# DLRM tower on one core: POOL's three waits on gram products taken out, and TensorE's order of matmuls rewritten around them

## Chip, cores and metric

One NeuronCore of a Trainium2 chip. The metric is the device time of one execution in microseconds (us), lower is better.

## The reference

For a batch of 512 rows: 26 embedding rows of 128 floats are looked up, one from each of 26 tables; with the dense vector they make 27 vectors per batch row. All pairwise dot products of those 27 vectors (351 of them) and the dense vector go through a three-layer perceptron.

```python
e = jnp.stack([tbl_0[ids[:, 0]], ..., tbl_25[ids[:, 25]]], axis=1)      # 512 x 26 x 128
sd = jnp.einsum('bfd,bd->bf', e, dense)
ss = jnp.einsum('bfd,bgd->bfg', e, e)
z = jnp.concatenate([dense, sd, ss[:, iu, ju]], axis=1)                 # iu, ju: f < g
h = jnp.concatenate([z, dense], axis=1)
h = jnp.maximum(h @ W_top1 + b_top1, 0.0)                               # 607 -> 512
h = jnp.maximum(h @ W_top2 + b_top2, 0.0)                               # 512 -> 256
y = h @ W_top3                                                          # 256 -> 1
```

## The kernel before

The batch is cut into four tiles of 128 rows (t = 0 to 3). Each engine runs its own list of instructions in the order in which the code writes it; semaphores tie the lists together.

The twelve small tables are read whole and looked up by TensorE as one-hot products (`look_up`), in the first 57 us. The other fourteen tables are gathered by POOL: 56 indirect DMAs (14 fields by 4 tiles), each of which fetches 128 rows of 512 bytes into `got[:, t, k, :]`. In each tile the fields form four groups (4, 4, 3 and 3 fields). When a group has landed, `turn_group(t, i)` transposes its fields on TensorE into one of three PSUM banks (`turn_ps`), and ScalarE's `move_group(t, i)` copies the bank to `vecs`, which frees it.

When all of a tile's vectors lie in `vecs`, `gram(t, part, PARTS)` makes the 27 x 27 products of each batch row: one small matmul for each row, in 8 parts of 32 matmul records (the trace shows two records for each f32 matmul of this kind, 256 in a tile). They all write the same two PSUM banks (`gram_ps`), so the gram of tile t+1 waits until VectorE has turned tile t's out of them (`pair_products(t)`: two 32x32-block transposes into `zfull`, counted by `z_ready`). ScalarE (`near_pairs(t)`) and VectorE then pack the pairs, TensorE transposes them (`turn_pairs(t)`), VectorE copies them to `zt` (`zt_copy(t)`, counted by `zt_ready`).

The perceptron runs in three blocks g of 256, 128 and 128 batch rows: `layer1_dense(g, [n])` (one 128-column slice n of the first layer over the dense vector), `layer1_pairs(g)` (the same over the pairs; it needs `zt` of all tiles of the block), `layer2(g)`, `layer3(t)`. Block 0 covers tiles 0 and 1.

POOL's list has three waits: before gathers 39, 41 and 51 it waits for the gram of tile 0, 1 and 2.

```python
PAUSES = (39, 41, 51)
...
if t * len(GATHERED) + k in PAUSES:
    pool.wait_ge(gram_done, PAUSES.index(t * len(GATHERED) + k) + 1)
```

TensorE's order after the look-ups is written out by hand, one call a line; so is ScalarE's. The lines that the rows name: L263 gather, L304 copy of the last look-up, L309 `move_group`, L329 `near_pairs`, L512 `turn_group`, L524 `gram`, L534 `turn_pairs`, L541 `layer1_dense`, L548 `layer1_pairs`, L561 `layer2`, L569 `layer3`, L427 and L429 the two transposes.

Of the kernel before, what the change touches and what calls it, by code (L numbers as in the profile page):

```python
# [14 lines left out]
P = 128  # L15
# [5 lines left out]
H1, H2 = 512, 256  # L21
# [7 lines left out]
GATHERED = [f for f in range(FIELDS) if f not in ONEHOT]  # L29
GROUP = [4, 4, 3, 3]  # L30
GROUPS = len(GROUP)
# [24 lines left out]
MARKS = [[(c, [x for x, _ in q].index(c), [s for x, s in q if x == c][0], [x for x, _ in q].count(c))  # L56
          for c in sorted({x for x, _ in q})] for q in COLS]
TURN_BANKS = 3

PAUSES = (39, 41, 51)  # L60

PARTS = 8

# [11 lines left out]
ZCH = 3  # L75
# [5 lines left out]
NT1, NT2 = H1 // P, H2 // P  # L81
# [29 lines left out]
def dlrm_tower(nc, ids, ids_oh, dense_t, oh_tables, tables, w1_pairs, w1_dense, w2, w3, b1, b2, ident, rows, out):  # L111
    ctx = ExitStack()
    with ctx:  # L113
# [11 lines left out]
        ident_sb = sb("ident_sb", [P, P])  # L125
# [11 lines left out]
        zt = sb("zt", [ZK, ZCH, 2 * P])  # L137
        w1p_sb = sb("w1p_sb", [ZK, ZCH, H1])
# [116 lines left out]
        @block.gpsimd  # L255
        def _(pool):
            pool.wait_ge(ids_in, 16)
            for t in range(TILES):
                for i, k in ((i, k) for i in range(GROUPS) for k in range(GROUP_AT[i], GROUP_AT[i + 1])):
                    at = t * FIELDS + GATHERED[k]  # L260
                    if t * len(GATHERED) + k in PAUSES:
                        pool.wait_ge(gram_done, PAUSES.index(t * len(GATHERED) + k) + 1)
                    nc.gpsimd.indirect_dma_start(  # L263
                        out=got[:, t, k, :], out_offset=None, in_=tables[k],
                        in_offset=bass.IndirectOffsetOnAxis(ap=ids_sb[:, at:at + 1], axis=0),
                    ).then_inc(gathered[t][i], 16)

        @block.scalar
        def _(act):
# [37 lines left out]
            def move_group(t, i):  # L307
                act.wait_ge(turned, GROUPS * t + i + 1)
                nc.scalar.activation(  # L309
                    vecs[:, t * P:(t + 1) * P, GROUP_SLOT[i]:GROUP_SLOT[i] + GROUP[i]],  # L310
                    turn_ps[(GROUPS * t + i) % TURN_BANKS][:, 0:GROUP[i] * P].rearrange("d (s b) -> d b s", s=GROUP[i]),
                    ACT.Copy).then_inc(vecs_moved, 1)

            def relu_h1a(g):
                act.wait_ge(h1_done, 2 * g + 1)
                for n in range(NT1 // 2):
                    nc.scalar.activation(h1[:, n, PLACE[g]:PLACE[g] + SIZE[g]], h1_at[g][n], ACT.Relu, bias=b1_sb[:, n:n + 1]
                                         ).then_inc(h1a_ready, 1)
# [6 lines left out]
            def near_pairs(t):  # L325
                act.wait_ge(z_ready, 2 * t + 1)
                if t > 0:
                    act.wait_ge(zt_done, t)
                nc.scalar.activation(pairs[:, 0:NEAR, :], walk(0, NEAR), ACT.Copy).then_inc(near_ready, 1)  # L329
# [39 lines left out]
            move_group(1, 3)  # L369
            act.wait_ge(weights_in, 6 * 16)  # L370
            move_group(2, 0)
            near_pairs(0)
            move_group(2, 1)
            near_pairs(1)
            relu_h1a(0)
            move_group(2, 2)
            move_group(2, 3)
            relu_h2(0)
            move_group(3, 0)
            near_pairs(2)  # L380
            move_group(3, 1)
            relu_h1a(1)
            move_group(3, 2)
            move_group(3, 3)

            act.wait_ge(z_ready, 2 * (TILES - 1) + 1)
            act.wait_ge(zt_done, TILES - 1)
# [94 lines left out]
        def _(pe):  # L482
            def look_up(u):
# [19 lines left out]
                                            stop=(c == CHUNKS[SETS[u // 2][s]] - 1))  # L503
                last.then_inc(looked_up, 1)

            def turn_group(t, i):
                n = GROUPS * t + i
                pe.wait_ge(gathered[t][i], 16 * GROUP[i])
                if n >= TURN_BANKS:
                    pe.wait_ge(vecs_moved, n + 1 - TURN_BANKS)  # L510
                for k in range(GROUP[i]):
                    last = nc.tensor.transpose(turn_ps[n % TURN_BANKS][:, k * P:(k + 1) * P], got[:, t, GROUP_AT[i] + k, :],  # L512
                                               ident_sb[:])
                last.then_inc(turned, 1)

            def gram(t, part=0, parts=1):
                if part == 0:
                    pe.wait_ge(vecs_moved, GROUPS * t + GROUPS)
                    if t > 0:
                        pe.wait_ge(z_ready, 2 * t)  # L520
                for b in range(BLK * part // parts, BLK * (part + 1) // parts):
                    for j in range(QUADS):
                        v = vecs[:, t * P + BLK * j + b, 0:SLOTS]
                        last = nc.tensor.matmul(gram_ps[BLK * j:BLK * j + SLOTS, b, 0:SLOTS], v, v,  # L524
                                                start=True, stop=True)
                if part == parts - 1:
                    last.then_inc(gram_done, 1)

            def turn_pairs(t, c0=0):
                pe.wait_ge(near_ready, t + 1 if c0 == 0 else t + 2)  # L530
                for c in range(c0, ZCH):
                    if ZF * (c + 1) > NEAR >= ZF * c:
                        pe.wait_ge(pairs_ready, t + 1)
                    last = nc.tensor.transpose(zt_ps[0:ZK, c * P:(c + 1) * P],  # L534
                                               pairs[:, ZF * c:ZF * (c + 1), :].rearrange("b f s -> b (f s)"),
                                               ident_sb[:])
                last.then_inc(zt_done, 1)

            def layer1_dense(g, parts=range(NT1)):
                for n in parts:  # L540
                    nc.tensor.matmul(h1_at[g][n], w1d_sb[:, 0, n * P:(n + 1) * P], dense[:, FROM[g]:FROM[g] + SIZE[g]],  # L541
                                     start=(n % 2 == 0), stop=False, skip_group_check=True)

            def layer1_pairs(g, c0=0):
                pe.wait_ge(zt_ready, g + 2)
                for n in range(NT1):
                    for c in range(c0, ZCH):
                        last = nc.tensor.matmul(h1_at[g][n], w1p_sb[:, c, n * P:(n + 1) * P],  # L548
                                                zt[:, c, PLACE[g]:PLACE[g] + SIZE[g]],
                                                start=False, stop=(c == ZCH - 1), skip_group_check=True)  # L550
                    if n % 2 == 1:
                        last.then_inc(h1_done, 1)
# [44 lines left out]
            look_up(10)  # L597
            look_up(11)
            turn_group(1, 3)
            pe.wait_ge(fixed_ready, SET_COUNT)  # L600
            pe.wait_ge(dense_moved, 1)
            gram(0, 0, PARTS)
            pe.wait_ge(weights_in, 6 * 16)
            pe.wait_ge(w1_summed, 1)
            gram(0, 1, PARTS)
            pe.wait_ge(fixed_ready, SET_COUNT + 1)
            gram(0, 2, PARTS)
            layer1_dense(0, [0])
            gram(0, 3, PARTS)
            gram(0, 4, PARTS)  # L610
            gram(0, 5, PARTS)
            layer1_dense(0, [1])
            gram(0, 6, PARTS)
            gram(0, 7, PARTS)
            turn_group(2, 0)
            gram(1, 0, PARTS)
            gram(1, 1, PARTS)
            gram(1, 2, PARTS)
            turn_pairs(0)
            gram(1, 3, PARTS)  # L620
            gram(1, 4, PARTS)
            gram(1, 5, PARTS)
            layer1_dense(0, [2])
            gram(1, 6, PARTS)
            gram(1, 7, PARTS)
            layer1_dense(0, [3])
            turn_group(2, 1)
            pe.wait_ge(zt_ready, 1)
            turn_pairs(1)
            turn_group(2, 2)  # L630
            layer1_pairs(0)
            turn_group(2, 3)
            layer2(0)
            gram(2, 0, PARTS)
            gram(2, 1, PARTS)
# [1 line left out]
            pe.wait_ge(h2_far_ready, 1)  # L637
            layer1_dense(1, [0])
            gram(2, 2, PARTS)
            gram(2, 3, PARTS)  # L640
            layer1_dense(1, [1])
            gram(2, 4, PARTS)
            gram(2, 5, PARTS)
            layer1_dense(1, [2])
            gram(2, 6, PARTS)
            layer1_dense(1, [3])
            gram(2, 7, PARTS)
            turn_group(3, 0)
            layer3(0)
            layer3(1)  # L650
            turn_pairs(2)
            turn_group(3, 1)
            layer1_pairs(1)
            turn_group(3, 2)
            turn_group(3, 3)
            pe.wait_ge(vecs_moved, GROUPS * (TILES - 1) + 2)
            layer1_dense(2, [0])
            gram(3, 0, PARTS)
            gram(3, 1, PARTS)
            layer1_dense(2, [1])  # L660
            gram(3, 2, PARTS)
            gram(3, 3, PARTS)
            layer1_dense(2, [2])
            gram(3, 4, PARTS)
            gram(3, 5, PARTS)
            layer1_dense(2, [3])
            gram(3, 6, PARTS)
            gram(3, 7, PARTS)
            layer2(1)
# [54 lines left out]
```

## Time and profile before

| | |
|---|---|
| median of 3 runs | 120.85 us (119.97 to 121.12) |
| the profiled execution, its own time | 118.62 us |
| its span (first to last instruction) | 116.4 us |
| mean granted TensorE clock | 0.968 of 2.4 GHz |
| busy: TensorE matmul, weight load | 101.0 us, 81.6 us |
| busy: VectorE, ScalarE, POOL | 58.5, 55.8, 61.9 us |
| instructions | 3272, of which TensorE 2928 |

Times in the rows are from the start of the span. The profiled execution is 2.2 us longer than its span, for what lies around it. TensorE has two rows, PE for matmuls and PEld for the weight loads that go with them, which overlap.

### The profile page before, as it was taken

What the parts mean: (1) busy time and instruction counts of PE and PEld (TensorE: products, weight loads), DVE (VectorE), ACT (ScalarE), POOL (GpSimd) and SP (SyncE); (2) the same over time, 40 slices, a digit from 0 to 9 for tenths busy, and PEclk for the clock granted to TensorE, in tenths of its full rate; (3) what the DMA queues carried; (4) which work ended last, traced back from release to release, by engine and by line L of the source; (5) the groups of instructions that cost most, each with busy time, mean ns of one, the idle gap of its engine ahead of it and who ended that gap; (6) DMA issues with size and microseconds to landing.
All of it is one profiled execution on the core that took longest, in us unless ns stands there. A gap on an engine that the chain in (4) does not pass through costs nothing.

```text
span 116.4 us, 3272 instructions
## 1 busy us (share of the span) xinstructions
PE 101.0 (87%) x1464; PEld 81.6 (70%) x1464; DVE 58.5 (50%) x83; ACT 55.8 (48%) x73; POOL 61.9 (53%) x60
## 2 busy tenths in 40 slices
PE   4999999999999999999995459599996895859980
PEld 2368888888888888788773447388874784758980
DVE  1399998899779979892003311700210612007220
ACT  4139999976999999990311100304300332103210
POOL 0777787878777877787752300776710663000000
PEclk9999999999999999999999557999999999999998
DMA  2979968576787499931120200121210021000000
GB/s 60 272 297 365 303 197 269 201 233 190 200 322 229 128 365 273 325 89 45 45 65 8 51 6 0 42 54 45 59 37 6 23 51 45 6 0 6 0 0 1
DMA packets 6111, 14.29 MB, mean 123 GB/s; under 512 B 2141, under 2 KB 2269, under 8 KB 6098
## 3 DMA queue, kind: packets, MB, share of 16 engines
q1 hardware_dynamic: 4162, 10.41, 28.1%
q0 software_dynamic: 1792, 3.67, 11.2%
q8 instruction: 11, 0.18, 0.7%
q10 hardware_dynamic: 144, 0.01, 0.1%
q14 instruction: 2, 0.02, 0.0%
HBM read 14.09 MB, written 0.00 MB: 121 GB/s over the span
## 4 chain that ended last, share of the span: by engine, by line
PE 65%; issue 14%; POOL 11%; DVE 3%; DMA 2%; POOLq 1%; ACT 1%
POOL got L263 11%; PE h_ps L497 10%; PE h_ps L501 10%; PE gram_ps L497 10%; PE gram_ps L501 10%; PE gram_ps L524 8%; PE turn_ps L577 5%; PE turn_ps L512 3%; DMA got<-tbl,ids_sb 2%; PE h_ps L541 2%; PE turn_ps L561 2%; PE turn_ps L548 2%; PE zt_ps L534 1%; PE turn_ps L541 1%; POOLq L113 1%
## 5 line engine op out<-in xcount | busy, mean ns | idle before, releaser
L263 POOL DMA_INDIRECT got<-tbl,ids_sb x56 | 61.7, 1102 | 34.8 <-PE gram_ps L524 16.5
L412 DVE TENSOR_SCALAR onehot<-ids_bc,rows_sb 128x1024 fp32r<-128x1024 int16 (+1 forms) x42 | 29.0, 750 | 5.7 <-DMA ids_bc<-ids_oh 3.5
L309 ACT ACTIVATE vecs<-turn_ps 128x512 f32<-128x512 f32 (+1 forms) x16 | 8.7, 544 | 28.5 <-PE turn_ps L512 28.5
L524 PE MATMUL gram_ps<-vecs 128*27 128x27 f32 x1024 | 13.3, 199 | 7.1 <-issue 5.3
L524 PEld LDWEIGHTS gram_ps<-vecs 128*27 128x27 f32 x1024 | 11.2, 111 | 10.8 <-issue 7.4
L414 DVE TENSOR_TENSOR lo<-raw,hi 128x1024 fp32r<-128x1024 f32 (+2 forms) x12 | 15.4, 1287 | 1.3 <-ACT hi L283 1.3
L497 PE MATMUL gram_ps<-onehot,hi 128*128 128x512 f32 x50 | 13.2, 407 | 0.0
L497 PE MATMUL h_ps<-onehot,hi 128*128 128x512 f32 x52 | 13.1, 396 | 0.0
L283 ACT ACTIVATE hi<-raw 128x1024 fp32r<-128x1024 f32 (+2 forms) x11 | 12.3, 1115 | 1.3 <-DMA raw<-oh 1.3
L501 PE MATMUL h_ps<-onehot,lo 128*128 128x512 f32 x52 | 12.8, 389 | 0.0
L501 PE MATMUL gram_ps<-onehot,lo 128*128 128x512 f32 x50 | 12.3, 390 | 0.0
L427 DVE STREAM_TRANSPOSE zfull<-gram_ps 128x864 f32<-128x864 f32 x3 | 3.2, 1083 | 17.5 <-PE gram_ps L524 17.5
L298 ACT ACTIVATE onehot<-dist,rows_sb 128x1024 fp32r<-128x1024 f32 x10 | 11.5, 1154 | 0.3
L295 ACT ACTIVATE dist<-ids_bc,rows_sb 128x1024 f32<-128x1024 int16 x10 | 11.5, 1145 | 0.0
L501 PEld LDWEIGHTS h_ps<-onehot,lo 128*128 128x128 f32 x52 | 9.8, 188 | 2.0
L497 PEld LDWEIGHTS h_ps<-onehot,hi 128*128 128x128 f32 x52 | 9.5, 188 | 1.9
L501 PEld LDWEIGHTS gram_ps<-onehot,lo 128*128 128x128 f32 x50 | 9.4, 188 | 2.0
L497 PEld LDWEIGHTS gram_ps<-onehot,hi 128*128 128x128 f32 x50 | 9.1, 188 | 2.2 <-issue 0.5
L512 PE MATMUL turn_ps<-ident_sb,got 128*128 128x128 f32 x56 | 8.9, 276 | 1.2 <-DMA got<-tbl,ids_sb 1.2
L548 PE MATMUL h_ps<-zt,w1p_sb 117*128 117x256 f32 (+1 forms) x48 | 8.4, 331 | 0.5 <-DVE zt L441 0.5
L512 PEld LDWEIGHTS turn_ps<-ident_sb,got 128*128 128x128 f32 x56 | 6.7, 140 | 3.0 <-DMA got<-tbl,ids_sb 1.8
L548 PEld LDWEIGHTS h_ps<-zt,w1p_sb 117*128 117x128 f32 x48 | 7.2, 191 | 1.6 <-DVE zt L441 1.0
(51 smaller groups left out, 77.3 us busy)
## 6 DMA issues: line engine op xcount, KB each, us to landing
raw<-oh SPq DMA_DIRECT2D x7, 512.0 KB, 4.8
ids_bc<-ids_oh SPq DMA_DIRECT2D x6, 256.0 KB, 5.0
raw<-oh SPq DMA_DIRECT2D x2, 640.0 KB, 4.1
raw<-oh SPq DMA_DIRECT2D x2, 576.0 KB, 3.9
got<-tbl,ids_sb POOLq DMA_INDIRECT x56, 3.6
w1p_sb<-w_pairs SPq DMA_DIRECT2D x1, 702.0 KB
raw<-oh SPq DMA_DIRECT2D x2, 256.0 KB, 4.1
w1d_sb<-w_dense SPq DMA_DIRECT2D x1, 512.0 KB
```

The costliest lines, as they stand in the source:

```text
L263: nc.gpsimd.indirect_dma_start(out=got[:, t, k, :], out_offset=None, in_=tables[k], in_offset=bass.IndirectOffsetOnAxis(ap=ids_sb[:, at:at ...
L283: nc.scalar.activation(hi[:, u % 2, 0:width(u)], raw[:, u % RAWS, 0:width(u)], ACT.Copy).then_inc(hi_ready, 1)
L295: nc.scalar.activation(far, row_numbers, ACT.Square, bias=rows_sb[:, ROW_COLS + c:ROW_COLS + c + 1]).then_inc(dist_ready, 1)
L298: nc.scalar.activation(there, far, ACT.Relu, bias=rows_sb[:, 2 * ROW_COLS:], scale=-1.0).then_inc(oh_act, 1)
L309: nc.scalar.activation(vecs[:, t * P:(t + 1) * P, GROUP_SLOT[i]:GROUP_SLOT[i] + GROUP[i]], turn_ps[(GROUPS * t + i) % TURN_BANKS][:, 0:GRO ...
L412: nc.vector.tensor_scalar(there, row_numbers, rows_sb[:, c:c + 1], None, ALU.is_equal).then_inc(oh_dve, 1)
L414: nc.vector.tensor_tensor(lo[:, u % 2, 0:width(u)], raw[:, u % RAWS, 0:width(u)], hi[:, u % 2, 0:width(u)], ALU.subtract).then_inc(lo_read ...
L497: nc.tensor.matmul(banks[:, s, :], hi[:, u % 2, q * DIM:(q + 1) * DIM], onehot[:, u % 2, q * BATCH:(q + 1) * BATCH], start=(c == 0), stop= ...
L501: last = nc.tensor.matmul(banks[:, s, :], lo[:, u % 2, q * DIM:(q + 1) * DIM], onehot[:, u % 2, q * BATCH:(q + 1) * BATCH], start=False, s ...
L512: last = nc.tensor.transpose(turn_ps[n % TURN_BANKS][:, k * P:(k + 1) * P], got[:, t, GROUP_AT[i] + k, :], ident_sb[:])
L524: last = nc.tensor.matmul(gram_ps[BLK * j:BLK * j + SLOTS, b, 0:SLOTS], v, v, start=True, stop=True)
L548: last = nc.tensor.matmul(h1_at[g][n], w1p_sb[:, c, n * P:(n + 1) * P], zt[:, c, PLACE[g]:PLACE[g] + SIZE[g]], start=False, stop=(c == ZCH ...
```

## The change

POOL's three waits go: gathers 39 to 55, the last seventeen, follow each other as the first 39 do. TensorE's order is rewritten:

- `turn_group(2, 0)` goes ahead of gram 0, `turn_group(2, 1)` into it, `turn_group(2, 2)` behind it; all four slices of `layer1_dense(0)` lie in or right behind gram 0.
- `layer1_pairs(0)`, 24 records of 256 columns between gram 1 and gram 2, becomes `layer1_pairs_of_tile`: tile 0's half (24 records of 128 columns) is spread through gram 1, tile 1's half stays between the grams.
- `layer1_pairs(1)` is spread through gram 3, and `layer3(0)`, `layer3(1)` go into gram 2.
- `keep_busy` is called four times where TensorE would wait: one matmul of 256 columns whose result nobody reads.

ScalarE's order of moves follows it. The diff:

```diff
-PAUSES = (39, 41, 51)
...
-                    if t * len(GATHERED) + k in PAUSES:
-                        pool.wait_ge(gram_done, PAUSES.index(t * len(GATHERED) + k) + 1)
...
             move_group(2, 0)
+            move_group(2, 1)
             near_pairs(0)
-            move_group(2, 1)
+            move_group(2, 2)
             near_pairs(1)
+            move_group(2, 3)
             relu_h1a(0)
-            move_group(2, 2)
-            move_group(2, 3)
             relu_h2(0)
             move_group(3, 0)
             near_pairs(2)
             move_group(3, 1)
-            relu_h1a(1)
             move_group(3, 2)
             move_group(3, 3)
+            relu_h1a(1)
...
+            def keep_busy(bank, moved):
+
+                pe.wait_ge(vecs_moved, moved)
+                nc.tensor.matmul(turn_ps[bank][:, 0:H2], ident_sb[:], w2_sb[:, 0, :], start=True, stop=True)
...
+            def layer1_pairs_of_tile(t, parts=range(NT1)):
+                pe.wait_ge(zt_ready, t + 1)
+                for n in parts:
+                    for c in range(ZCH):
+                        last = nc.tensor.matmul(h1_at[0][n][:, t * P:(t + 1) * P], w1p_sb[:, c, n * P:(n + 1) * P],
+                                                zt[:, c, t * P:(t + 1) * P],
+                                                start=False, stop=(c == ZCH - 1), skip_group_check=True)
+                    if t == 1 and n % 2 == 1:
+                        last.then_inc(h1_done, 1)
...
             turn_group(1, 3)
+            turn_group(2, 0)
             pe.wait_ge(fixed_ready, SET_COUNT)
             pe.wait_ge(dense_moved, 1)
             gram(0, 0, PARTS)
+            gram(0, 1, PARTS)
             pe.wait_ge(weights_in, 6 * 16)
             pe.wait_ge(w1_summed, 1)
-            gram(0, 1, PARTS)
             pe.wait_ge(fixed_ready, SET_COUNT + 1)
+            layer1_dense(0, [0])
             gram(0, 2, PARTS)
-            layer1_dense(0, [0])
             gram(0, 3, PARTS)
+            layer1_dense(0, [1])
             gram(0, 4, PARTS)
             gram(0, 5, PARTS)
-            layer1_dense(0, [1])
+            layer1_dense(0, [2])
             gram(0, 6, PARTS)
+            turn_group(2, 1)
             gram(0, 7, PARTS)
-            turn_group(2, 0)
+            layer1_dense(0, [3])
+            turn_group(2, 2)
+            keep_busy(2, 2 * GROUPS + 1)
             gram(1, 0, PARTS)
             gram(1, 1, PARTS)
+            turn_pairs(0)
             gram(1, 2, PARTS)
-            turn_pairs(0)
             gram(1, 3, PARTS)
             gram(1, 4, PARTS)
+            layer1_pairs_of_tile(0, [0])
             gram(1, 5, PARTS)
-            layer1_dense(0, [2])
+            layer1_pairs_of_tile(0, [1])
             gram(1, 6, PARTS)
+            layer1_pairs_of_tile(0, [2])
             gram(1, 7, PARTS)
-            layer1_dense(0, [3])
-            turn_group(2, 1)
-            pe.wait_ge(zt_ready, 1)
+            layer1_pairs_of_tile(0, [3])
+            turn_group(2, 3)
+            keep_busy(0, 2 * GROUPS + 2)
+            keep_busy(0, 2 * GROUPS + 2)
             turn_pairs(1)
-            turn_group(2, 2)
-            layer1_pairs(0)
-            turn_group(2, 3)
+            keep_busy(0, 2 * GROUPS + 2)
+            layer1_pairs_of_tile(1)
             layer2(0)
             gram(2, 0, PARTS)
...
             gram(2, 2, PARTS)
+            layer1_dense(1, [1])
             gram(2, 3, PARTS)
-            layer1_dense(1, [1])
+            layer3(0)
             gram(2, 4, PARTS)
+            layer1_dense(1, [2])
             gram(2, 5, PARTS)
-            layer1_dense(1, [2])
+            layer3(1)
             gram(2, 6, PARTS)
             layer1_dense(1, [3])
             gram(2, 7, PARTS)
             turn_group(3, 0)
-            layer3(0)
-            layer3(1)
+            turn_group(3, 1)
+            turn_group(3, 2)
             turn_pairs(2)
-            turn_group(3, 1)
-            layer1_pairs(1)
-            turn_group(3, 2)
             turn_group(3, 3)
             pe.wait_ge(vecs_moved, GROUPS * (TILES - 1) + 2)
             layer1_dense(2, [0])
+            layer1_pairs(1, parts=[0])
             gram(3, 0, PARTS)
             gram(3, 1, PARTS)
             layer1_dense(2, [1])
+            layer1_pairs(1, parts=[1])
             gram(3, 2, PARTS)
...
             layer1_dense(2, [3])
+            layer1_pairs(1, parts=[3])
             gram(3, 6, PARTS)
             gram(3, 7, PARTS)
             layer2(1)
```

## Rows read from the trace of the kernel before

**Rows 1.** The page, the chain that ended last, by engine: shares of the span.

```profile
PE 65%; issue 14%; POOL 11%; DVE 3%; DMA 2%; POOLq 1%; ACT 1%
```

**Rows 2.** Busy time by stretch, cut at each gram's start and end; its columns head it.

```profile
core 0: us, PE busy (x) PEld busy (x) DVE busy (x) ACT busy (x) POOL busy (x), PEclk, DMA share, GB/s
57.63:62.79 5.16, 4.37 (x261) 3.32 (x261) 0.00 (x0) 1.09 (x2) 2.01 (x3) 1.00 0.18 41
62.79:64.67 1.88, 0.65 (x13) 0.44 (x5) 1.70 (x3) 1.04 (x2) 1.19 (x2) 0.96 0.00 0
64.67:72.28 7.61, 5.38 (x262) 4.41 (x262) 0.89 (x2) 0.00 (x0) 0.69 (x1) 0.56 0.09 22
72.28:84.96 12.68, 11.18 (x63) 9.27 (x56) 3.46 (x6) 3.18 (x7) 9.43 (x10) 1.00 0.19 48
84.96:90.66 5.70, 4.58 (x265) 3.76 (x264) 0.48 (x1) 0.00 (x0) 0.00 (x0) 1.00 0.08 17
90.66:99.69 9.03, 6.78 (x62) 5.83 (x51) 3.19 (x6) 3.31 (x7) 4.71 (x5) 1.00 0.15 38
99.69:104.96 5.27, 4.09 (x262) 3.50 (x263) 0.00 (x0) 0.00 (x0) 0.00 (x0) 1.00 0.02 3
104.96:116.40 11.44, 8.02 (x72) 7.68 (x67) 3.73 (x9) 2.33 (x8) 0.00 (x0) 0.97 0.01 2
57.63:104.96 47.33, 37.02 (x1157) 30.53 (x1158) 9.71 (x17) 8.62 (x18) 18.04 (x20) 0.93 0.12 30
64.40:71.20 6.80, 4.30 (x196) 3.80 (x197) 1.13 (x3) 0.17 (x1) 0.94 (x1) 0.51 0.10 24
```

**Rows 3.** Waits of PE from 57.6 to 105 us: total, times, longest.

```profile
PE gram_ps L524 <- issue: 5.3, 4, 2.2
```

**Rows 4.** Timeline of POOL: start, duration, what, [idle before and its releaser].

```profile
59.31 0.94 POOL L263 DMA_INDIRECT got<-tbl,ids_sb  x1 [0.30 <-issue]
...
72.63 0.94 POOL L263 DMA_INDIRECT got<-tbl,ids_sb  x1 [7.27 <-PE gram_ps L524]
...
96.06 0.94 POOL L263 DMA_INDIRECT got<-tbl,ids_sb  x1 [0.30 <-issue]
```

**Rows 5.** The chain that ended last, in order of time: start, duration, what.

```profile
30.79 0.33 PE turn_ps L512 x3
...
60.68 0.63 PE h_ps L541 x2
...
66.00 2.23 issue
...
70.72 0.96 PE h_ps L541 x2
...
96.06 2.46 DMA got<-tbl,ids_sb
...
103.33 1.18 issue
```

**Rows 6.** Timeline of PE from 72 us on.

```profile
74.59 0.56 PE L534 MATMUL zt_ps<-ident_sb,pairs 128*117 128x128 f32 x3 [1.18 <-ACT pairs L329]
...
75.79 5.45 PE L548 MATMUL h_ps<-zt,w1p_sb 117*128 117x256 f32 x24 [0.32 <-DVE zt L441]
...
81.41 3.62 PE L561 MATMUL h_ps<-h,w_sb 128*128 128x256 f32 x16
...
91.16 0.95 PE L569 MATMUL zt_ps<-w_sb,dist 128*128 128x1 f32 x8
...
94.07 2.94 PE L548 MATMUL h_ps<-zt,w1p_sb 117*128 117x128 f32 x24 [0.21 <-DVE zt L441]
```

**Rows 7.** DMA queue of instructions (packets, MB, share), and two short stretches (columns as above).

```profile
q8 instruction: 11, 0.18, 0.7%
...
65.40:65.80 0.40, 0.40 (x48) 0.40 (x39) 0.00 (x0) 0.00 (x0) 0.00 (x0) 0.50 0.18 41
...
101.60:102.00 0.40, 0.40 (x19) 0.28 (x23) 0.00 (x0) 0.00 (x0) 0.00 (x0) 1.00 0.20 41
```

More of the change, by code:

```diff
@@ L542, in layer1_dense, with layer1_pairs @@
                                      start=(n % 2 == 0), stop=False, skip_group_check=True)
-            def layer1_pairs(g, c0=0):
+            def layer1_pairs_of_tile(t, parts=range(NT1)):
[7 more added lines that the diff above has]
+                        last.then_inc(h1_done, 1)
+            def layer1_pairs(g, c0=0, parts=range(NT1)):
                 pe.wait_ge(zt_ready, g + 2)
-                for n in range(NT1):
+                for n in parts:
                     for c in range(c0, ZCH):
@@ L663, in _ @@
             layer1_dense(2, [2])
+            layer1_pairs(1, parts=[2])
             gram(3, 4, PARTS)
```

## The prediction

> **What bounds the kernel now.** I read the chain that ended last first, then the busy time by stretch, then the waits and the lines in order of time around each gap. Up to 57.6 us the look-ups run, nearly all TensorE, and the change touches none of that but one `turn_group`. From there on the chain names POOL (11% of the span), DMA and "issue" (14%) beside TensorE's 65% [rows 1]: the gathers of tiles 2 and 3 start again only when gram 1 has ended, at 72.63, the last is issued at 96.06 and takes 2.46 us to land, and then come the last `turn_group`, its move, and gram 3 [rows 4, 5]. So by the chain POOL's waits bound the kernel. The stretches say something less simple: from 57.63 to 104.96, 47.33 us, TensorE was busy for 37.02, and idle for 10.3 us [rows 2]. It was nearly the bound itself, since the stretch of the ten unbroken gathers, 72.28 to 84.96, has it busy for 11.18 of 12.68. The idle time by stretch is 0.8 in gram 0, 1.2 between grams 0 and 1, 2.2 in gram 1, 1.5 before gram 2, 1.1 in gram 2, 2.3 before gram 3, 1.2 in gram 3 [rows 2]. Only the 2.3 is the gathers' in the end. What stands inside the grams, 5.3 us in four pieces with the longest 2.2, was released by nothing that the profile shows ("issue") [rows 3]. Beyond that the granted clock was 0.51 from 64.40 to 71.20 [rows 2], the 1.2 GHz level, after a stretch in which TensorE had been busy for 0.65 of 1.88 us.
>
> **The stalls inside the grams.** The queue of instructions moved 0.18 MB in 11 packets, for TensorE's 2928 instructions: 16 KB a packet, 64 bytes an instruction, hence about 256 instructions, 128 matmuls with their loads, in one fetch [rows 7]. A gram has 256 records, so two fetches fall due in each. One was moved at 65.4 to 65.8 and gram 1, stalled since 66.00, went on at 68.23; one at 101.6 to 102.0 and gram 3, stalled since 103.33, went on at 104.51 [rows 5, 7]: about 2.5 us from the transfer to the first instruction of it in both, and I estimate one more us from the call to the transfer. My rule: TensorE must spend about 3.4 us on 128 records, or it waits for the rest. A bare gram spends 1.5 us on them (its 256 records take 4.37 us with two `layer1_dense` slices of 0.63 each [rows 2, 5], so 3.1 us or less by themselves). The change puts longer matmuls between the parts, so a block lasts longer. It doesn't remove the fetches.
>
> The Trainium skill, Runtime: NRT & Kernel Launch, section "Instruction fetch mechanics", has the same blocks of 16 KiB and 256 instructions, and says that crossing one is mostly hidden, because the sequencer dispatches more slowly than the fetches fill. The trace disagrees with the hiding: four pieces of idle time and 5.3 us.
>
> **Part by part.** Shift is the new time of an event less the old. Durations at full clock: `layer1_dense` slice of 256 columns 0.63 (0.96 at the lower clock), `turn_group` 0.33 for three fields, so 0.44 for four [rows 5]; 24 records of 256 columns 5.45, of 128 columns 2.94, so 0.23 and 0.12 each; the eight of `layer3` 0.95, `layer2(0)` 3.62 [rows 6].
>
> POOL. Gathers 39 to 55 follow at 1.25 us each (0.94 and 0.30 idle) after the one at 59.31 [rows 4]: 41 starts at 63.1, 45 at 68.1, 55 at 79.3 + 1.25 = 80.6, landed by 83.1 with the 2.46 of [rows 5]. Tile 2's last group lands near 65.5 and is wanted near 73, tile 3's last near 83 and wanted near 91: no gather is waited for any more, with about 8 us in hand. If VectorE slowed them, that is where it would have to show; it hardly works then.
>
> Gram 0. It starts 0.27 later, for `turn_group(2, 0)` (0.44, less the 0.17 that TensorE idled there). Inside, 4.37 of work gains a dense slice (0.63) and `turn_group(2, 1)` (0.44), for 5.44. The stall of 0.8: the block is 1.07 longer less than that, so between 0 and 0.7 stays; I take 0.3. End 63.6 (was 62.79).
>
> Gap to gram 1. It is VectorE's: from gram 0's end to gram 1's start 1.88, both before and after [rows 2]; the last dense slice, `turn_group(2, 2)` and `keep_busy` (0.63 + 0.33 + 0.46, two records of 256 columns) lie in it and cost nothing; the cover left is 0.46. ScalarE's `near_pairs(0)` now stands behind `move_group(2, 1)`, which is turned 0.8 us before VectorE is done with the first transpose, so it doesn't wait. Gram 1 starts at 65.5 (was 64.67).
>
> Gram 1. 5.38 of work was 1.1 too long by the low clock (a dense slice 0.96 for 0.63, the same ratio on three transposes, and a tenth to a fifth on 192 small records), so 4.3. It loses a dense slice, gains three slices of tile 0's pairs (18 records by 0.12, 2.2): 5.9. Stalls: the second block due in it lasts 2.7 us by the order, so 0.7. The first is the open one. Before, it cost 2.2 (66.00 to 68.23), and its fetch was moved only at 65.4, 0.8 us after gram 1's wait had ended, as if the call had stood behind that wait [rows 5, 7]. By my count of the order its block now has 48 records ahead of that wait instead of 35, and lasts 4 us in all. From below: nothing, if the call goes out at once; from above 2.1, if it again goes out at the wait's end. The other blocks' calls waited for nothing, so I take nothing. With the clock at its full level, gram 1 ends at 65.5 + 6.6 = 72.1 (was 72.28).
>
> Between grams 1 and 2. Slice 3 of the pairs 0.73, `turn_group(2, 3)` 0.33, two `keep_busy` 0.9: to 74.1. `turn_pairs(1)` is held by the transposes and copies as before, its last record ended 2.9 us after gram 1 (72.28 to 75.15, [rows 2, 6]), less the 0.2 that stood for ScalarE's `move_group(2, 0)`; so 74.8, `keep_busy` inside the copy of `zt`, pairs of tile 1 from 75.4 by 2.94, `layer2(0)` 3.62: 81.9 (was 84.96). The stretch falls from 12.68 to 9.8, most of it as 5.45 becomes 2.94 there.
>
> Gram 2. 4.58 and `layer3` 0.95 is 5.5, with two blocks of 2.8 and 3.1 us, so stalls of 0.6 and 0.3 (1.12 before): 6.4, ends 88.3 (was 90.66).
>
> Between grams 2 and 3. Three `turn_group`s 1.2, then `turn_pairs(2)` waits for its copies, 2.6 us after gram 2's end as above, the last `turn_group` 0.33, a dense slice 0.4, a slice of pairs 0.73: 4.2 to 4.5 instead of 9.03, since layer 3, three quarters of the pairs and the gathers' wait are no longer in it. Gram 3 starts at 92.7 (was 99.69).
>
> Gram 3. 4.09 and three slices of pairs 2.2: 6.3, and 0.7 to 0.9 of stall (a block of 2.5 us by the order; 1.18 before): 7.1, ends at 99.8 (was 104.96). The tail of 11.44 is the same chain.
>
> Sum: 0.8 + 0 - 1.0 - 2.9 + 0.7 - 4.6 + 1.8 = -5.2 from gram 0's end to gram 3's, counted with its late start. TensorE's starts after a wait run slower than these sums (37.02 of busy time before, 36 by the same durations with 1.1 for the clock), so I give 0.6 back: 4.6 less. Profiled execution: 118.62 - 4.6 = 114.0. It stood 1.9% below the median of the runs; the same ratio gives 120.85 x 114.0 / 118.62 = 116.2.
>
> What speaks against taking the waits away: seventeen gathers of 64 KB now run during grams 0 and 1, and the Trainium skill, Trainium Kernel Development and Optimization, section "Key Constraints", says that all queues run on the same 16 DMA engines and interleave. In the rows the fetch at 65.4 stood alone at 41 GB/s, 16 KB in 0.4 us. By the rows a gather keeps its 64 KB in the engines for well under its 1.25 us, so a fetch behind one is late by at most 0.8; over the three blocks due from 60 to 72 us that is 2.4 at worst, in the range.
>
> **Rivals.** (a) The first fetch of gram 1 goes out behind the wait again: 2.1 later, all of it on TensorE's path, 2.5 gained: 118.3. The row of 66.00 speaks for it, the 48 records ahead of the wait against. (b) Nothing is left of the stalls, since the block before already lies far enough ahead: 2.7 more gained, 113.5. This is the Trainium skill's rule of hidden fetches. Against it stand [rows 3] and blocks that are still under 3.4 us. (c) No change: (a), and the clock falls after the gap before gram 1 and stays at 0.5 for 7 us as before; on gram 1's 5.9 of work, now richer in long matmuls, that costs 3 (0.96 for 0.63 on those): 4.6 - 2.1 - 3.0 = -0.5, 121.4. TensorE is idle for about 0.5 of 1.88 in that gap now, against 1.2, which speaks against it. (d) Slower: the clock falls there and comes back only after `layer2(0)`. Gram 1 costs 3, and the pairs and `layer2(0)` behind it, 6.6 at full level, cost another 6 to 7: 4.6 - 9.5 = -4.9, 125.8. The change is a loss from the point at which the low stretch lasts beyond about 76 us. Against it: from 72.28 on, the clock was full through gaps as long as those that remain. (e) The change does nothing for the reason that the chain was POOL's and something else of POOL's remains: the gathers land about 8 us early, so I give it nothing of its own.
>
> **How the numbers follow.** Forecast 0.60, (a) 0.19, (b) 0.08, (c) 0.07, (d) 0.06. Range: from (b) up to beyond (a), with half a us more of stalls: 113.8 to 119.3. A difference of 1%, 1.2 us, is about what a measurement of this kernel can tell from none. Faster by more: forecast, (a), (b) less the edge of (a): 0.84; within 1%: 0.09; slower: 0.07.
>
> **What would show it.** Right: gathers to 80.6 us without a gap; no wait of TensorE on `got` after 57 us; granted clock full from 57 us on; gram 3 ended near 99.8; "issue" ahead of the gram's records 2 to 3 us instead of 5.3; gram 2 starting near 82. Wrong: a fall of the granted clock between 64 and 82; "issue" of 2 us right after gram 1's start; or a fetch moved in the same stretch as two gathers and late by more than 0.8. The median's 1.9% above the profiled execution is the number that I can explain least.

## The result, and the profile after

The changed kernel takes 113.8 us in the median of 10 runs (112.28 to 114.78), the kernel before, run beside it, 120.61 (118.54 to 122.8): ratio 0.9474, 95% interval 0.9395 to 0.9553. Every ratio here is taken from the fast runs alone, those within 1.5% of the fastest of their kernel, so it can differ a little from that of the two medians. A second series, against 118.8 us of the kernel before, gave 0.9459 (0.9407 to 0.9512). The profiled execution took 113.3 us, 5.3 less than that of before.

The page's chain, by engine, has no POOL in it any more:

```profile
PE 86%; DVE 6%; issue 4%; ACT 1%
```

The stretches of [rows 2], cut again at each gram's start and end (same columns; busy time of PE first):

```profile
58.29:64.79 6.50, 5.97 (x268) 4.35 (x268) 0.00 (x0) 1.89 (x4) 4.78 (x6) 1.00 0.22 56
64.79:66.65 1.86, 1.19 (x8) 0.71 (x7) 1.69 (x3) 0.69 (x3) 1.55 (x2) 1.00 0.30 71
66.65:73.12 6.47, 6.35 (x277) 5.41 (x277) 0.90 (x2) 0.29 (x1) 4.95 (x6) 1.00 0.23 55
73.12:82.88 9.76, 9.49 (x71) 7.93 (x59) 3.46 (x6) 2.21 (x5) 6.69 (x8) 1.00 0.24 55
82.88:88.81 5.93, 5.77 (x273) 4.86 (x272) 0.48 (x1) 0.00 (x0) 0.00 (x0) 1.00 0.02 4
88.81:93.07 4.26, 3.70 (x36) 2.95 (x26) 2.59 (x4) 2.43 (x5) 0.00 (x0) 1.00 0.02 4
93.07:99.83 6.76, 6.20 (x282) 5.50 (x281) 0.56 (x2) 0.62 (x2) 0.00 (x0) 1.00 0.02 5
99.83:111.10 11.27, 8.02 (x74) 7.68 (x67) 3.78 (x10) 2.32 (x8) 0.00 (x0) 0.94 0.01 2
58.29:99.83 41.54, 38.67 (x1187) 31.71 (x1186) 9.69 (x17) 8.14 (x18) 17.97 (x19) 1.00 0.15 35
```

From gram 0's start to gram 3's end it is 41.54 us instead of 47.33. TensorE does 1.65 us more (38.67 against 37.02, of which I had estimated 1.1 to be due to the low clock), and its idle time falls from 10.3 to 2.9. Gram 0 itself starts 0.66 later, 0.4 of it from the warm-up matmuls (6.61 us, before 6.19), which the change doesn't touch. The granted clock is 1.00 in every stretch but the tail, where [rows 2] had 0.56 in gram 1.

PE's waits from 57 to 102 us (total, times, longest), against 5.3 us of "issue" in [rows 3]:

```profile
PE gram_ps L525 <- issue: 0.7, 2, 0.5
PE gram_ps L525 <- DVE zfull L425: 0.7, 1, 0.7
PE h_ps L559 <- issue: 0.6, 1, 0.6
PE zt_ps L535 <- ACT pairs L325: 0.4, 1, 0.4
PE h_ps L549 <- DVE zt L437: 0.2, 1, 0.2
```

The 0.6 ahead of the pairs is of the same kind, so 1.3 us of stalls are left. No wait on `got` is. POOL's last gather, 96.06 in [rows 4]:

```profile
81.00 0.95 POOL L259 DMA_INDIRECT got<-tbl,ids_sb  x1 [0.30 <-issue]
```

### The profile page after: what moved, and what is told of

Read it like the earlier page. It is cut to its first block, busy times and chain, and to the rows that moved or that the text cites. A ratio compares the mean times of both kernels' runs of the same rounds, so it can differ in the third digit from the quotient of the medians.

```text
span 111.1 us, 3335 instructions
## 1 busy us (share of the span) xinstructions
PE 103.5 (93%) x1496; PEld 83.4 (75%) x1496; DVE 58.4 (53%) x83; ACT 55.6 (50%) x73; POOL 62.4 (56%) x60
## 3 DMA queue, kind: packets, MB, share of 16 engines
q0 software_dynamic: 1792, 3.67, 11.9%
## 4 chain that ended last, share of the span: by engine, by line
PE 86%; DVE 6%; issue 4%; ACT 1%
PE gram_ps L525 11%; PE h_ps L493 11%; PE h_ps L497 11%; PE gram_ps L493 10%; PE gram_ps L497 10%; PE turn_ps L588 6%; PE h_ps L549 5%; PE turn_ps L513 4%; PE h_ps L542 3%; PE h_ps L572 3%; PE h_ps L559 3%; DVE zfull L423 2%; PE zt_ps L535 2%; PE turn_ps L572 2%; PE zt_ps L580 2%
## 5 line engine op out<-in xcount | busy, mean ns | idle before, releaser
L525 PEld LDWEIGHTS gram_ps<-vecs 128*27 128x27 f32 x1024 | 10.7, 104 | 5.6 <-issue 3.8
L513 PE MATMUL turn_ps<-ident_sb,got 128*128 128x128 f32 x56 | 8.4, 275 | 0.0
L588 PE MATMUL turn_ps<-h 128*128 128x512 f32 x8 | 6.6, 1002 | 1.5 <-DVE h L397 1.5
L549 PE MATMUL h_ps<-zt,w1p_sb 117*128 117x128 f32 x48 | 6.7, 286 | 0.2 <-DVE zt L437 0.2
```

The costliest lines, as they stand in the source:

```text
L549: last = nc.tensor.matmul(h1_at[0][n][:, t * P:(t + 1) * P], w1p_sb[:, c, n * P:(n + 1) * P], zt[:, c, t * P:(t + 1) * P], start=False, st ...
L588: nc.tensor.matmul(turn_ps[2][:], h1[:, 0, 0:P], h1[:, 0:2, :].rearrange("p n b -> p (n b)"), start=True, stop=True)
```

## The experiments

Each ratio is to the kernel before, run in the same series on the same chip. PE timelines have the columns of [rows 6]. The profiled executions differ by up to 1.8 us in when gram 0 starts, for reasons outside the edits (the warm-up, and in some a wait for a gather in the look-ups: 1.55 us in that of experiment 1), so I compare them from gram 0's start: to the end it is 58.8 us in the kernel before and 52.8 in the changed one.

**1. The waits out, nothing else.**

```diff
-PAUSES = (39, 41, 51)
...
-                    if t * len(GATHERED) + k in PAUSES:
-                        pool.wait_ge(gram_done, PAUSES.index(t * len(GATHERED) + k) + 1)
```

> The kernel before with POOL's three waits taken out and nothing else. My theory (TensorE was nearly the bound already, the gathers' own share was the 2.3 us of idle time ahead of gram 3): gathers end near 81 us, the idle time on got goes, the stalls inside the grams and the lower clock stay, the span falls by 1.5 to 2.5 us, ratio 0.98 to 0.99. Rival (the chain was right, POOL's waits bound the kernel): most of the change's 5.3 us, ratio 0.955 or below. Second rival (the waits kept gathers off the fetches): stalls inside the grams grow by 1 us or more and the ratio is 1.0 or above.

Measured: 118.28 us, 0.9946 (0.9906 to 0.9985). The wait on `got` ahead of gram 3 is gone, three of the four stalls stay (3.8 of 5.3 us), and the one in gram 1 is nearly whole:

```profile
PE gram_ps L521 <- issue: 3.8, 3, 1.8
...
69.32 0.24 PE L521 MATMUL gram_ps<-vecs 128*27 128x27 f32 x4 [1.78 <-issue]
```

In the profile, gram 0's start to the end of the span falls by 2.4 us (116.4 - 57.63 = 58.8 to 115.7 - 59.33 = 56.4), as expected. Over the runs it is 0.5%, less than the 1 to 2% expected: the profiled execution had a mean clock of 0.985, most of the others 0.956 to 0.971, and it flatters the kernel. Both rivals fall: POOL's waits didn't bound the kernel by themselves, and without them the stalls didn't grow. The page's chain had named POOL, since it follows one thread, and TensorE ran beside it all but full.

**2. The order without the waits' removal.**

```diff
+PAUSES = (39, 41, 51)
...
+                    if t * len(GATHERED) + k in PAUSES:
+                        pool.wait_ge(gram_done, PAUSES.index(t * len(GATHERED) + k) + 1)
```

> The changed kernel with POOL's three waits put back before gathers 39, 41 and 51. My theory: the new order alone needs the gathers early: tile 2's last group is wanted near 74 us and lands near 77, tile 3's last gathers start again at gram 2's end, 89, and land near 97.5, so gram 3 starts near 98 instead of 93; span 115 to 116, ratio 0.98 to 0.99, and the two parts together give more than their sum. Rival (the order is what brought the gain): within 1 us of the changed kernel, ratio 0.95.

Measured: 121.12 us, 1.0127 (1.0035 to 1.0218), span 118.9. That the new order alone doesn't bring the gain held; that it would still be 1 to 2% faster did not, it is slower, and the span 3 us longer than I expected. The new order turns each group as early as it can, and now stood waiting for it at three places, and with the last two the clock fell (0.5 from 96.4 to 103.2 us).

```profile
PE turn_ps L517 <- DMA got<-tbl,ids_sb: 7.8, 3, 3.0
...
76.54 0.55 PE L517 MATMUL turn_ps<-ident_sb,got 128*128 128x128 f32 x3 [1.97 <-DMA got<-tbl,ids_sb]
...
95.55 0.55 PE L517 MATMUL turn_ps<-ident_sb,got 128*128 128x128 f32 x3 [3.05 <-DMA got<-tbl,ids_sb]
...
99.19 0.90 PE L517 MATMUL turn_ps<-ident_sb,got 128*128 128x128 f32 x3 [2.77 <-DMA got<-tbl,ids_sb]
```

Alone one part gives half a per cent and the other costs one; together they give five.

**3. No unread matmuls.** The changed kernel less its four calls of `keep_busy`.

```diff
-            keep_busy(2, 2 * GROUPS + 1)
...
-            keep_busy(0, 2 * GROUPS + 2)
-            keep_busy(0, 2 * GROUPS + 2)
...
-            keep_busy(0, 2 * GROUPS + 2)
```

> The changed kernel without its four unread matmuls. If they only lie in waits and do nothing: same time as the changed kernel, ratio 0.945 to 0.95, span 111.1, granted clock full. If they hold the clock: the clock falls to 0.5 somewhere between 64 and 82 us and the span grows by 3 us or more, ratio 0.97 or above. My guess is the first, 0.65 to 0.35.

Measured: 113.42 us, 0.951 (0.9443 to 0.9576), not to be told from the change. In the profiled execution the clock did fall, behind gram 1, and the pairs of tile 1 took 4.44 us instead of 2.94:

```profile
PEclk9999999999999999999999999996699999999999
...
67.41 0.96 PE L525 MATMUL gram_ps<-vecs 128*27 128x27 f32 x64 [1.10 <-DVE zfull L425]
...
77.22 4.44 PE L549 MATMUL h_ps<-zt,w1p_sb 117*128 117x128 f32 x24 [0.65 <-DVE zt L437]
```

The four runs have a mean clock of 0.985, 0.995, 0.980 and 0.998, those of the changed kernel 0.994 to 1.000. That suggests that the four matmuls hold the clock in part of the executions; they are worth less than these runs can tell. The clock fell at 77.0 us, after two waits of 0.83 and 0.65; the wait of 1.10 ahead of gram 1, as long as that of the kernel before (1.23), left it full.

**4. Half a block more of instructions.** In the kernel before, behind the warm-up:

```diff
+            for _ in range(32):
+                nc.tensor.matmul(turn_ps[2][:, 0:27], h1[:, 0, 0:P], h1[:, 0, 0:27], start=True, stop=True)
```

> The kernel before with 32 small unread matmuls (64 records, 128 instructions, half a block of 256) more at the start, where they cost some 1 to 2 us. My theory (the stalls inside the grams are instruction fetches): every fetch and every stall moves 64 records earlier in the order: the stall 33 records into the seventh part of gram 0 is found 64 records ahead of that, the one 61 records from gram 1's end of the first three parts likewise, and the sum of the stalls changes. Rival (the stalls belong to their places, a bank or a buffer or a semaphore that is late there): the stalls stay at the same matmuls with the same lengths.

Measured: 127.07 us, 1.0598 (1.049 to 1.0707). The stalls moved with the count of instructions:

```profile
69.81 0.75 PE L524 MATMUL gram_ps<-vecs 128*27 128x27 f32 x67
71.57 0.41 PE L524 MATMUL gram_ps<-vecs 128*27 128x27 f32 x29 [1.01 <-issue]
...
76.57 0.67 PE L524 MATMUL gram_ps<-vecs 128*27 128x27 f32 x57
79.08 0.52 PE L524 MATMUL gram_ps<-vecs 128*27 128x27 f32 x39 [1.84 <-issue]
```

In gram 0 the stall comes after 96 + 67 = 163 of its records, before after 225 (96 + 96 + 33); in gram 1 after 96 + 57 = 153, and the one after 92 is gone. The two are 255 records apart with what lies between, which is two blocks. More than that: count TensorE's records from the start of the program, and the stalls inside the grams stand at the same counts in the profiles of all fourteen kernels and repeats, 468 or 469, 596, 723 or 724, 977, 1105, 1231, 1358 or 1359 and 1487, a multiple of 127 or 128 apart. That the idle time inside the grams is instruction fetches is shown. The price of 7 us is another thing: gram 0 starts 10.4 us later, at 68.04 (last section), and from there to the end this kernel is faster than the one before, 56.9 us against 58.8.

**5. Sixteen small records ahead of gram 1's wait.** Kernel 1 of this list with:

```diff
...
             turn_group(2, 0)
+            pe.wait_ge(vecs_moved, 7)
+            for _ in range(8):
+                nc.tensor.matmul(turn_ps[0][0:27, 0:27], ident_sb[:, 0:27], ident_sb[:, 0:27], start=True, stop=True)
             gram(1, 0, PARTS)
```

> The kernel before without POOL's three waits, and with 8 more unread matmuls of 27 columns (16 records, about 0.2 us) between gram 0 and the wait ahead of gram 1. It tests why the stall in gram 1 lasted 2.2 us (1.8 without POOL's waits). My theory: the call for the next block of instructions goes out only after some 36 to 46 records of the current one have been passed on, and gram 1's wait stood 35 records behind the crossing; with 51 ahead of it the fetch is moved about 1 us after gram 0's last stall or crossing instead of 1 us after the wait, gram 1's stall goes, and the span falls by 1 to 2 us against the kernel without waits. Rival (the call always waits for the end of such a wait, or the gathers hold it up): the fetch is again moved about 1 us after gram 1 starts, and the stall of 1.8 stays.

Measured: 114.29 us, 0.9533 (0.9416 to 0.9649). This is the main finding: the old order, no pairs moved into a gram, nothing but the waits out and 16 records that nobody reads, and by the ratios nine tenths of the change's gain are there (4.7 of 5.3%). Against kernel 1 that is 4.1%, nearly 5 us, where I expected 1 to 2; in the profiles it is 2.0, from 56.4 to 54.3.

```profile
62.66 0.42 PE L521 MATMUL gram_ps<-vecs 128*27 128x27 f32 x31 [0.74 <-issue]
...
63.60 0.62 PE L615 MATMUL turn_ps<-ident_sb 128*27 128x27 f32 x16
64.90 0.83 PE L521 MATMUL gram_ps<-vecs 128*27 128x27 f32 x76 [0.68 <-DVE zfull L426]
66.33 0.35 PE L521 MATMUL gram_ps<-vecs 128*27 128x27 f32 x20 [0.60 <-issue]
```

The block that begins at 62.66 ends at 65.7 and the next is there at 66.33. Its packet on the instruction queue starts at 63.94, 1.3 us after the crossing (the first record of a block, where the stall before it ends) and ahead of gram 1's start. Without the 16 records, in kernel 1, it starts at 66.98, 0.9 us after gram 1 had started, and gram 1 stalled for 1.78. The DMA view of 63.9 to 64.0 here, and of 66.9 to 67.0 in kernel 1:

```profile
q8 instruction: 1, 0.02, 69.2%
...
q8 instruction: 1, 0.02, 58.2%
```

The mean clock of these four runs is 0.985 to 1.000, of kernel 1's ten 0.928 to 0.985, and I take this for the reason why the runs differ by more than the two profiles (kernel 1's had one of its fullest clocks); no trace of a run with a lower clock shows it.

The 16 records do two things, though. They put the crossing 51 records ahead of gram 1's wait instead of 35, and they fill part of that wait (0.68 us idle instead of 1.47), which could hold the clock by itself. In the kernel before the clock fell in that wait, at 64.5, 1.5 us ahead of the stall. Against this rival stand experiment 3, where 1.10 us idle there and an early fetch left the clock full, and experiment 9, where 0.44 idle and a late fetch brought it down. A run that fills the wait and leaves the fetch late in this kernel was not made, so how the gain divides between the two isn't shown.

**6. Gram 1 without long matmuls.** In the changed kernel the four slices of tile 0's pairs go behind gram 1.

```diff
-            layer1_pairs_of_tile(0, [0])
...
-            layer1_pairs_of_tile(0, [1])
...
-            layer1_pairs_of_tile(0, [2])
...
-            layer1_pairs_of_tile(0, [3])
+            layer1_pairs_of_tile(0)
```

> The changed kernel with tile 0's pairs (four slices, 24 records) all behind gram 1, none inside it. My theory (long matmuls inside a gram give the fetch its time): the same work, but gram 1's later block lasts 1.5 to 1.8 us instead of 3.4, so it stalls for 1.5 to 2 us; the span grows by as much, less what the pairs hide of the gap behind gram 1 (up to 0.8): plus 0.7 to 1.5, ratio 0.955 to 0.96. Rival (the gain of spreading is only that the work moved): no stall, the same time, ratio 0.947.

```profile
67.50 1.94 PE L525 MATMUL gram_ps<-vecs 128*27 128x27 f32 x139
71.05 0.80 PE L525 MATMUL gram_ps<-vecs 128*27 128x27 f32 x53 [1.61 <-issue]
```

The stall of 1.61 us came as expected, and the clock fell after it; gram 0's start to the end is 54.4 us in the profile against 52.8. The runs don't confirm a price: the median is 113.74 us, with two runs at 112.1 and 112.8 with a clock above 0.995, and two at 114.7 and 115.1 with 0.985; the ratio, 0.9411 (0.9281 to 0.954), rests on the first two. What long matmuls inside gram 1 are worth stays open.

**7. Gram 3 without long matmuls.** All of `layer1_pairs(1)` ahead of gram 3.

```diff
-            layer1_pairs(1, parts=[0])
+            layer1_pairs(1)
...
-            layer1_pairs(1, parts=[1])
...
-            layer1_pairs(1, parts=[2])
...
-            layer1_pairs(1, parts=[3])
```

> The changed kernel with the whole of layer 1's pairs of block 1 ahead of gram 3, none inside it. My theory: the stall of 0.56 in gram 3 becomes 1.1 to 1.3 as in the kernel before, span plus 0.6, ratio near 0.952; nothing else moves. Rival: no change.

Measured: 114.0 us, 0.9559 (0.9449 to 0.9669). The stall is 1.53 us where the changed kernel has 0.56, more than expected; the span of the profiled execution is the same 111.1, and the ratio is within the noise of the change's. The clock was 1.000 in all four runs, so a stall of 1.5 us need not bring it down.

```profile
99.02 0.24 PE L525 MATMUL gram_ps<-vecs 128*27 128x27 f32 x4 [1.53 <-issue]
```

**8. The blocks shifted in the changed kernel.** Ahead of the warm-up, 32 unread matmuls of 27 by 27:

```diff
+            for _ in range(32):
+                nc.tensor.matmul(turn_ps[2][0:27, 0:27], h1[:, 0, 0:27], h1[:, 0, 0:27], start=True, stop=True)
```

> The changed kernel with 32 unread matmuls of 27 by 27 (64 records, 128 instructions, half a block) ahead of the four that warm TensorE up. My theory: fetches and stalls move 64 records earlier; these small ones cost 1 to 2 us at the start at the lower clock, so that the stretch from gram 0's start to the end must be compared (52.8 us in the changed kernel): it stays within 1 us, with the stalls in other places. Rival (these calls fall well by luck of their place): the stretch grows by 2 us or more.

They cost nothing at the start: gram 0 begins at 58.33, in the changed kernel at 58.29. The stalls are now 1.41 in gram 1 and 0.74 in gram 3, and the stretch from gram 0 to the end 53.6 instead of 52.8. The four runs took 114.04, 115.33, 118.0 and 118.99 us, the last two with a clock of 0.971 and 0.966; no ratio can be given from them. By the profile my theory holds (within 1 us), by the runs of 118.0 and 118.99 the rival does (2 us or more), and the place of the crossings matters. That the stall of 1.41 us is what brought the clock down in those two is likely but not shown: the trace is of an execution with the clock at 1.000.

**9. The late call put into the changed kernel.** The same with `range(55)`, 110 records: now a crossing falls 31 records ahead of gram 1's wait; in the changed kernel it is 49 by the trace.

> The changed kernel with 55 unread matmuls of 27 by 27 (110 records) ahead of the warm-up, where 32 of them cost nothing. They move every crossing of a block of instructions so that one falls about 30 records ahead of gram 1's wait, instead of 48. My theory (a call goes out only some 36 to 46 records behind the crossing): the fetch is moved about 1 us after gram 1 starts, gram 1 stalls for 1.5 to 2.2 us some 95 to 100 records in, often the clock falls with it, and the median rises by 2.5 to 5 us: ratio 0.97 to 0.985. Rival: the place doesn't matter, ratio 0.95.

Measured: 117.73 us, 0.9911 (0.9863 to 0.9958), against 0.9459 for the changed kernel in the same series.

```profile
67.46 0.95 PE L525 MATMUL gram_ps<-vecs 128*27 128x27 f32 x64 [0.44 <-DVE zfull L425]
...
71.30 1.05 PE L525 MATMUL gram_ps<-vecs 128*27 128x27 f32 x67 [2.05 <-issue]
72.28 1.65 PE L549 MATMUL h_ps<-zt,w1p_sb 117*128 117x128 f32 x6
```

The packet was moved at 69.0, 1.6 us after gram 1 started; the stall is 2.05, the clock falls (0.5 from 70.4 to 77.3), and six records of pairs take 1.65 us instead of 0.94. From gram 1's start to gram 2's it is 20.4 us, as in the kernel before (20.3); the changed kernel has 16.2 and 16.6 in its two profiles. The medians lie 5.0 us apart (117.73 against 112.72), but not all of that is the late fetch: the 110 records cost something at the start, where gram 0 begins at 60.01, in the changed kernel at 58.29 and 59.13, and other stalls moved. Some 4 of the change's 6 us hang on where one block of instructions begins.

**10. The waits kept, the call early.** The kernel before with the 16 small records of experiment 5.

> The kernel before, POOL's waits kept, with the 8 small unread matmuls ahead of gram 1's wait (16 records). My theory: gram 1's stall goes from 2.2 to 0.6 and the clock holds, so gram 1 ends 2.5 to 3 us earlier, the gathers start again by as much earlier, and all behind them moves too: ratio 0.975 to 0.98; the gathers' wait ahead of gram 3 stays and keeps it above the 0.953 of the same kernel without waits. Rival (POOL's waits cost nothing once gram 1 is right): 0.953.

Measured: 114.56 us, 0.9639 (0.9588 to 0.969); mean clock 1.000 in three of four runs. More than expected. What is left of POOL's waits stands ahead of gram 3:

```profile
95.74 0.55 PE L512 MATMUL turn_ps<-ident_sb,got 128*128 128x128 f32 x3 [1.29 <-DMA got<-tbl,ids_sb]
```

So the early call alone (with the filled wait of experiment 5) brings 3.6%, the waits' removal alone 0.5%, both 4.7%; the intervals of the first and the last overlap.

**11. A slice of layer 1 behind gram 3, and the changed kernel again.**

```diff
-            layer1_dense(2, [3])
             layer1_pairs(1, parts=[3])
             gram(3, 6, PARTS)
             gram(3, 7, PARTS)
+            layer1_dense(2, [3])
```

> The changed kernel with the last slice of the first layer over the dense vector (0.42 us) moved from inside gram 3 to behind it, where TensorE has 0.4 us free before the last pairs come. Expected: gram 3 ends 0.4 earlier, unless the shorter block gives it back as a stall; minus 0 to 0.4 us, ratio 0.944 to 0.947, at the edge of what can be told.

> The changed kernel once more, on the chip of the three above: ratio 0.947, clock 0.99 to 1.0.

Measured: 112.3 us, 0.9392 (0.9336 to 0.9447), and the changed kernel 112.72, 0.9459 (0.9407 to 0.9512). The slice lies where TensorE waited for the last pairs. It has the lower median of the two by the 0.4 us expected, and a lower ratio than expected; the two intervals overlap.

## Why the prediction was right, step by step

**The bound.** Right: TensorE, with POOL's chain beside it, not ahead of it. Experiment 1 has it: the waits alone are worth 0.5%, less than the 2.3 us that I had put to them.

**The gathers.** Right. The last starts at 81.0 (80.6 forecast, with gram 0 at 57.9 and not 58.29), and nothing waits for it.

**The stretches.** Gap between grams 0 and 1: 1.88 forecast, 1.86 measured; gram 1 6.6 and 6.47; between 1 and 2 9.8 and 9.76; gram 2 6.4 and 5.93; between 2 and 3 4.4 and 4.26; gram 3 7.1 and 6.76; the tail 11.44 and 11.27. Gram 0 is the one that is longer, 5.7 and 6.50: its work is 5.97 where I summed 5.44 (0.27 of that is the fourth dense slice, which starts at 64.52, inside that stretch), and its stall 0.52 where I took 0.3. Gram 3 ended at 99.83 where 99.8 stood in the text, and that it fits so well is luck: the start and gram 0 came 1.2 us later than forecast, the other stretches were 1.2 shorter.

**The stalls.** The mechanism was right (experiments 4, 6, 7), the size too large: my parts add up to 2.6 to 2.8 us, 1.3 were measured. The 0.7 in gram 1 didn't come, and of the 0.9 in gram 2 only 0.16. In gram 1 the mis-sized term is the slice of pairs: six records took 0.86 us of the chain, not 0.73, so the block is longer than the 2.7 us that I had counted, and just long enough. Its packet was moved at 68.46 and its first record ran near 71.35, 2.9 us later; in the second series' profile the same place has a stall of 0.21. In gram 2 the first packet was moved at 82.38, half a us ahead of the gram, which I hadn't counted. The fetches themselves I had partly misread. The "16 KB in 0.4 us" was the width of my window, not the time of the packet: it started at 65.59 and took 1.17 us, the one in gram 3 at 101.80 and 1.28, and all of these packets took 0.9 to 1.4. From a packet's start to its first record it is 2.3 to 2.7 us where TensorE waits for it, so my 2.5 holds. This disagrees with the Trainium skill's hidden crossings (Runtime: NRT & Kernel Launch, "Instruction fetch mechanics"), which was rival (b).

**The open fetch of gram 1.** I took "nothing" and named the late call as rival (a), at 2.1 us. That it went early, with 49 records ahead of the wait, was right. The price was too low: in experiment 9 the late call costs some 4 us, since the clock falls with it. Rival (c) had the two together, at 5.1 us, which is nearer, but I gave it 0.07 and (a) 0.19, as if the stall mostly came alone. That also means that the cause of most of the gain stood in my text as a side condition: I ascribed the shortened stretch to the long matmuls and the pairs moved into gram 1, and by experiments 5 and 11 nearly the same time comes without them.

**Profile and median.** This is where the number went wrong. The profiled execution took 113.3 us, forecast 114.0; the median 113.8, forecast 116.2. So 0.7 of the 2.4 us are in the execution, and 1.7 in the last step, in which I scaled it by the 1.9% between profile and median of the kernel before. In the changed kernel it is 0.4%. The kernel before ran with a mean clock of 0.943 to 0.985 in 11 runs of the last series, the changed one with 0.998 to 1.000: the 1.9% belonged, in part at least, to a clock that falls for a different time in each execution, and went with it. The median lies on the lower edge of my range, at 113.8, and that it isn't outside is luck. The edge itself was set wrong: the range was to begin at rival (b), which I had put at 113.5. The median came nearer to that than to my forecast, and yet the mechanism of (b) failed, since 1.3 us of stalls are left.

**Rivals (c), (d), (e)** didn't occur: the clock was full up to the tail. The seventeen gathers during grams 0 and 1 didn't hold up the fetches by anything that can be seen (packets 1.1 to 1.3 us after the crossing with and without them), so the sharing of the 16 DMA engines, which the Trainium skill (Trainium Kernel Development and Optimization, "Key Constraints") states for the queues of SP, ACT and POOL, cost nothing here that can be seen.

## What to carry to other kernels

"Issue" time in the middle of a run of small matmuls is to be counted in instructions: if the stalls lie 127 or 128 matmuls (or a multiple) apart, they are instruction fetches. TensorE must then spend 3.4 to 3.7 us on each block (in experiment 5, where each crossing stalls, two of them lie 3.67 and 3.73 us apart). Look then at what wait stands shortly behind a crossing: 30 to 35 records behind it the next fetch went out only after the wait, 47 or more behind it at once, and a few tiny unread matmuls decide between the two. And a stall of 2 us is to be priced with the fall of the clock that can follow it: it did so in experiment 9, with 1.5 us it did not in experiment 7.

## What the runs showed of the hardware that I had not expected

**The late call.** The packet starts 1.1 to 1.3 us after the crossing, with 47 to 51 records ahead of the wait (the changed kernel, experiments 3, 5, 10); 0.9 to 1.6 us after the wait's end, with 31 or 35 ahead (the kernel before, experiments 1, 9). The changed kernel has one more of the second kind, which costs it nothing: a crossing at 88.55, 30 records ahead of the wait for tile 2's pairs that ends at 90.64, and the packet at 92.08. Whether it is the count of instructions or the time that decides no run was made to separate. Where the traces differ, the count sorts them and the time doesn't: from the crossing to TensorE's first idle moment ahead of the wait it is 1.56 us in experiment 5, where the call was early, and 1.75 in experiment 9, by its count of records, where it was late.

**Small matmuls with a wide weight.** In experiment 4 the 64 records of 27 columns over a 128 x 128 weight took 127 ns each, some ten times a record of a gram (0.74 us for 64), and no less than other records over such a weight: 119 with one column (`layer3`, 0.95 for 8), 110 with 128 (`turn_group`, 0.44 for 4). During them the granted clock fell (0.5 from 13.8 to 20.7 us), though TensorE was never idle:

```profile
7.73 8.13 PE L580 MATMUL turn_ps<-h 128*128 128x27 f32 x64
15.68 3.76 PE L497 MATMUL gram_ps<-onehot,hi 128*128 128x512 f32 x8
...
PEclk9999756999999999999999999999999855999999
```

The first eight records of the look-up took 3.76 us instead of 2.41 in the kernel before. The same number with a weight of 27 columns (experiment 8) cost nothing; they stood ahead of the warm-up and not behind it, so the width isn't the only difference.
